# A feed-forward product kept in PSUM until its mix, in a decoder layer on one core

### What is the reference?

```python
def _quantum_transform(hidden, theta, w_real, w_imag):
    imag = w_imag * jnp.sin(theta + hidden * 0.1)
    quantum_phase = jnp.cos(theta) * w_real + jnp.sin(theta) * w_imag
    return hidden + quantum_phase * imag * 0.1
hidden = jnp.einsum('bsd,df->bsf', x, W1) + b1
q = _quantum_transform(hidden, quantum_phases, quantum_weights_real, quantum_weights_imag)
act = jax.nn.relu(q)
return jnp.einsum('bsf,fd->bsd', act, W2) + b2
```

### What was edited?

TensorE adds b1 into the product's PSUM bank with one more matmul per block: the stationary operand holds b1 as high and low parts (8 rows), and the moving operand picks the two rows of the block. ScalarE writes the whole turns of all blocks as int32 straight from PSUM. VectorE's difference and mix read the product from PSUM. A bank is therefore given free by the mix instead of by ScalarE's copy. ROUND_DVE is gone; the slots of the stages move, and the step between the blocks of group 2 is 3 slots instead of 2. Some constants are made at the head.

```diff
-F_STEP = (4, 4, 2, 1)
+F_STEP = (4, 4, 3, 1)
...
-    "f_first": 27, "f_turn": 29, "f_hid": 30, "f_frac": 30, "f_sine": 31, "f_mix": 33, "f_high": 34,
-    "f_low": 35, "f_second": 37,
+    "f_first": 27, "f_whole": 28, "f_frac": 29, "f_sine": 30, "f_mix": 31, "f_high": 32,
+    "f_low": 33, "f_second": 35,
...
-        "x2_high": 71, "x2_low": 72, "f_first": 74, "f_turn": 76, "f_hid": 77, "f_frac": 77, "f_sine": 78,
-        "f_mix": 79, "f_high": 83, "f_low": 81, "f_second": 83, "y_evac": 91, "out_turn": 88, "z3": 91,
+        "x2_high": 71, "x2_low": 72, "f_first": 74, "f_whole": 75, "f_frac": 76, "f_sine": 77,
+        "f_mix": 78, "f_high": 79, "f_low": 80, "f_second": 81, "y_evac": 91, "out_turn": 88, "z3": 91,
...
-        whole = [scr[:, 2560 + 512 * i:3072 + 512 * i] for i in range(2)]
+        whole = [scr[:, 2560 + 512 * i:3072 + 512 * i].bitcast(I32) for i in range(2)]
...
-        ROUND_DVE = (8, 9, 10, 12, 13, 14, 15)
...
-            def f_turn(m):
+            def f_whole(m):
 
                 f = m % FB
                 act.wait_ge(S["fin"], m + 1)
-                if m >= FB:
-                    act.wait_ge(S["al"], m - FB + 1)
-                av(turn[f], f_ps(m), ACT.Identity, bias=tbias[:, f:f + 1], scale=0.1 * INV_TWO_PI) \
-                    .then_inc(S["turn"], 1)
-                if m in ROUND_DVE:
-                    return
-                act.wait_ge(S["turn"], m + 1)
                 if m == 0:
                     act.wait_ge(S["gstore"], 16 * 8)
                 if m >= 2:
                     act.wait_ge(S["frac"], m - 1)
-                av(whole[m % 2], turn[f], ACT.Copy, bias=ROUND).then_inc(S["whole"], 1)
-
-            def f_hid(m):
-
+                av(whole[m % 2], f_ps(m), ACT.Identity, bias=tbias[:, f:f + 1], scale=0.1 * INV_TWO_PI) \
+                    .then_inc(S["whole"], 1)
...
-                av(hid[f], f_ps(m), ACT.Identity, bias=fc[:, 3 * FB + f:3 * FB + f + 1]).then_inc(S["fev"], 1)
...
-                av(turn[m % FB], turn[m % FB], ACT.Sin, scale=-TWO_PI_BELOW).then_inc(S["sine"], 1)
+                av(turn[f], turn[f], ACT.Sin, bias=sbias[:, f:f + 1], scale=TWO_PI_SAFE).then_inc(S["sine"], 1)
...
-                if m not in ROUND_DVE:
-                    dve.wait_ge(S["whole"], sum(k not in ROUND_DVE for k in range(m + 1)))
-                else:
-                    dve.wait_ge(S["turn"], m + 1)
-                    link(ts(whole[m % 2], turn[m % FB], ROUND, None, ALU.add))
-                stt(turn[m % FB], whole[m % 2], ROUND, turn[m % FB], ALU.subtract, ALU.subtract) \
+                dve.wait_ge(S["whole"], m + 1)
+                if m >= FB:
+                    dve.wait_ge(S["mix"], m - FB + 1)
+                stt(turn[m % FB], f_ps(m), 0.1 * INV_TWO_PI, whole[m % 2], ALU.mult, ALU.subtract) \
                     .then_inc(S["frac"], 1)
...
-                stt(hid[f], turn[f], cff[:, f:f + 1], hid[f], ALU.mult, ALU.add).then_inc(S["mix"], 1)
+                stt(hid[f], turn[f], cff[:, f:f + 1], f_ps(m), ALU.mult, ALU.add).then_inc(S["mix"], 1)
...
-                    pe.wait_ge(S["fev"], m - 1)
+                    pe.wait_ge(S["mix"], m - 1)
                 w = slice(f * P, (f + 1) * P)
-                three(f_ps(m), w1_h[:, w], w1_l[:, w], x2_h[:, :], x2_l[:, :], True, True,
+                if m == 0:
+                    pe.wait_ge(S["b1t"], 1)
+                    pe.wait_ge(S["b1c"], 2)
+                mm(f_ps(m), b1t[:, :], view(pick[:, f:f + 1], [[0, GT]]), start=True, stop=False)
+                three(f_ps(m), w1_h[:, w], w1_l[:, w], x2_h[:, :], x2_l[:, :], False, True,
```

More of the change, by code:

```diff
@@ L21 @@
 TWO_PI_BELOW = 6.283185
+TWO_PI_SAFE = 6.283183
 EPS = 1e-5
@@ L48 @@
 MULS = ("mul_ue", "mul_uo", "mul_ve", "mul_vo")
-PER_BLOCK = {"f_first", "f_turn", "f_hid", "f_frac", "f_sine", "f_mix", "f_high", "f_low", "f_second"}
-F_STEP = (4, 4, 2, 1)
+PER_BLOCK = {"f_first", "f_whole", "f_frac", "f_sine", "f_mix", "f_high", "f_low", "f_second"}
+F_STEP = (4, 4, 3, 1)
 LATE = {
@@ L165, in s4d_moe_ffn_decoder @@
         tp, tr = scr[:, 5536:5792], scr[:, 5792:6048]
-        cff, tbias = sb("cff", [P, FB]), sb("tbias", [P, FB])
+        consts = sb("consts", [P, 5 * FB])
+        cff, tbias, sbias = (consts[:, FB * i:FB * (i + 1)] for i in range(3))
+        b1c = consts[:, 3 * FB:5 * FB]
+        b1h = sb("b1h", [P, FB], F32R)
+        b1t, pick = sb("b1t", [2 * FB, P], F32R), sb("pick", [2 * FB, FB], F32R)
         stat = [sb(f"stat{i}", [P, TG, 6]) for i in range(3)]
         mv = [sb(f"mv{i}", [P, TG, 2]) for i in range(3)]
-        ve, rs, nmean, shift = ([sb(f"{n}{i}", [P, TG]) for i in range(4)] for n in ("ve", "rs", "nmean", "shift"))
+        norms = sb("norms", [P, 16 * TG])
+        ve, rs, nmean, shift = ([norms[:, TG * (4 * n + i):TG * (4 * n + i + 1)] for i in range(4)] for n in range(4))
         bank = ctx.enter_context(nc.psum_tensor("bank", [P, 8, 512], F32))
@@ L204, in s4d_moe_ffn_decoder @@
             "oev ot z2 stats2 var2 rstd2 xn2 x2t x2h x2l "
-            "fin turn whole fev frac sine mix ah ahp al fout "
+            "b1h b1c b1turn b1t "
+            "fin whole frac sine mix ah ahp al fout "
             "yev yt z3 stats3 var3 rstd3 res resd")
@@ L507, in gate_rows @@
                 av(gsum[:, GT * i:GT * (i + 1)], gsum_ps[i], ACT.Copy).then_inc(S["gev"], 1)
+            act.wait_ge(S["ffn"], 16)
+            av(b1h[:, :], fc[:, 3 * FB:4 * FB], ACT.Copy).then_inc(S["b1h"], 1)
             def head_gelu(i):
@@ L563, in f_turn @@
                     act.wait_ge(S["frac"], m - 1)
-                av(whole[m % 2], turn[f], ACT.Copy, bias=ROUND).then_inc(S["whole"], 1)
-            def f_hid(m):
-                f = m % FB
-                av(hid[f], f_ps(m), ACT.Identity, bias=fc[:, 3 * FB + f:3 * FB + f + 1]).then_inc(S["fev"], 1)
+                av(whole[m % 2], f_ps(m), ACT.Identity, bias=tbias[:, f:f + 1], scale=0.1 * INV_TWO_PI) \
+                    .then_inc(S["whole"], 1)
             def f_sine(m):
                 act.wait_ge(S["frac"], m + 1)
-                av(turn[m % FB], turn[m % FB], ACT.Sin, scale=-TWO_PI_BELOW).then_inc(S["sine"], 1)
+                f = m % FB
+                av(turn[f], turn[f], ACT.Sin, bias=sbias[:, f:f + 1], scale=TWO_PI_SAFE).then_inc(S["sine"], 1)
             def f_high(m):
@@ L590, in _ @@
                     high(t)
+                if t == 2:
+                    act.wait_ge(S["b1turn"], 1)
+                    av(b1t[:, :], y_ps[0:2 * FB, 0:P], ACT.Copy).then_inc(S["b1t"], 1)
                 if t == 6:
@@ L610, in _ @@
                     f_sine(m)
[L611 to L614, removed]
+                if (m := due("f_whole", t)) is not None:
+                    f_whole(m)
                 if (g := due("y_evac", t)) is not None:
@@ L815, in _ @@
             link(ts(tbias[:, :], rest[:, N:NA], INV_TWO_PI, None, ALU.mult))
-            link(stt(tbias[:, :], fc[:, 3 * FB:4 * FB], 0.1 * INV_TWO_PI, tbias[:, :], ALU.mult, ALU.add))
+            ts(sbias[:, :], tbias[:, :], TWO_PI_SAFE, None, ALU.mult)
+            dve.wait_ge(S["b1h"], 1)
+            nc.vector.tensor_copy(b1c[:, 0:FB], b1h[:, :].bitcast(F32))
+            tt(b1c[:, FB:2 * FB], fc[:, 3 * FB:4 * FB], b1h[:, :].bitcast(F32), ALU.subtract).then_inc(S["b1c"], 1)
+            tt(pick[:, :], ident[0:2 * FB, 0:FB], ident[0:2 * FB, FB:2 * FB], ALU.add).then_inc(S["b1c"], 1)
             def gate_block(n):
@@ L1064, in _ @@
                     second_product(t - LAG)
+                if t == 0:
+                    pe.wait_ge(S["b1c"], 1)
+                    nc.tensor.transpose(y_ps[0:2 * FB, 0:P], b1c[:, :], ident[:, :]).then_inc(S["b1turn"], 1)
                 if 1 <= t <= E:
```

### Where does the old version spend its time?

How to read it: one execution, slowest core, us unless ns; L and a number is a source line. 1 busy time by engine, 2 the same in 40 slices (tenths; PEclk the granted TensorE clock), 3 DMA queues, 4 the chain that set the end, 5 groups by cost and what they waited for, 6 DMA issues and landing times.

```text
span 218.3 us, 2420 instructions
## 1 busy us (share of the span) xinstructions
PE 172.0 (79%) x654; PEld 109.6 (50%) x654; DVE 176.6 (81%) x379; ACT 121.5 (56%) x217; POOL 143.5 (66%) x141
## 2 busy tenths in 40 slices
PE   0774885889999899694999997999977899467640
PEld 0331221134446676182688775888855666245420
DVE  7899999777664479689266999998999877988981
ACT  5589120122324834134579777879546878739732
POOL 7799948457554888438487995999774782062422
PEclk9999596589999999699999999999999699958885
DMA  4970003525066699520000000000000010001002
GB/s 170 415 295 0 2 0 96 97 86 114 0 96 134 183 218 243 180 109 0 0 0 3 0 0 0 0 5 2 0 0 0 2 48 3 0 0 48 2 2 96
DMA packets 6190, 14.45 MB, mean 66 GB/s; under 512 B 512, under 2 KB 640, under 8 KB 5792
## 3 DMA queue, kind: packets, MB, share of 16 engines
q1 hardware_dynamic: 6176, 14.30, 22.9%
HBM read 13.18 MB, written 1.11 MB: 65 GB/s over the span
## 4 chain that ended last, share of the span: by engine, by line
PE 23%; DVE 17%; POOL 10%; issue 9%; ACT 3%; POOLq 0%; ACTq 0%; DVEq 0%
PE bank L966 7%; POOL hb_l L431 7%; PE bank L962 7%; PE bank L963 6%; DVE scr L828 3%; POOL rs L421 3%; DVE stat L750 2%; PE bank L945 2%; DVE tbuf L745 2%; PE bank L970 1%; DVE tbuf L845 1%; DVE ppow L769 1%; DVE scr L769 1%; DVE uv L745 1%; DVE tbuf L838 1%
## 5 line engine op out<-in xcount | busy, mean ns | idle before, releaser
L431 POOL TENSOR_TENSOR hb_l<-scr,hb_h 128x512 fp32r<-128x512 f32 x64 | 90.7, 1429 | 34.6 <-ACT hb_h L547 34.4
L828 DVE SCALAR_TENSOR_TENSOR scr<-bank,gbuf 128x512 f32<-128x512 f32 x64 | 43.5, 684 | 27.3 <-PE bank L966 22.0
L547 ACT ACTIVATE hb_h<-scr 128x512 fp32r<-128x512 f32 x64 | 39.9, 629 | 42.8 <-DVE scr L828 42.3
L421 POOL TENSOR_TENSOR rs<-ve,nhalf 128x4 f32<-128x4 f32 x11 | 13.2, 1201 | 24.6 <-DVE ve L764 24.6
L962 PE MATMUL bank<-xt_h,win_h 128*128 128x512 f32 x64 | 27.5, 430 | 0.0
L966 PE MATMUL bank<-xt_l,win_h 128*128 128x512 f32 x64 | 25.6, 401 | 0.2 <-DVE xt_l L781 0.2
L962 PE MATMUL bank<-hb_h,wout_h 128*128 128x512 f32 x64 | 25.7, 401 | 0.1
L963 PE MATMUL bank<-xt_h,win_l 128*128 128x512 f32 x64 | 25.5, 398 | 0.0
L963 PE MATMUL bank<-hb_h,wout_l 128*128 128x512 f32 x64 | 25.4, 397 | 0.0
L966 PE MATMUL bank<-hb_l,wout_h 128*128 128x512 f32 x64 | 25.4, 396 | 0.0
L938 PE MATMUL bank<-gbuf,pairs 128*32 128x512 f32 x32 | 19.7, 747 | 4.2 <-DVE gbuf L723 4.1
(11 more groups left out here) (183 smaller groups left out, 326.6 us busy)
## 6 DMA issues: line engine op xcount, KB each, us to landing
gbuf<-gates SPq DMA_DIRECT2D x7, 1024.0 KB, 11.8
xs<-in_x_dram SPq DMA_DIRECT2D x1, 1024.0 KB, 5.1
gbuf<-in_w_in_dram SPq DMA_DIRECT2D x1, 1024.0 KB, 7.1
gbuf<-in_w_out_dram SPq DMA_DIRECT2D x1, 1024.0 KB, 10.4
gbuf<-gates SPq DMA_DIRECT2D x2, 512.0 KB, 6.7
out_dram<-scr SPq DMA_DIRECT2D x4, 256.0 KB, 2.5
gbuf<-in_gate_id_dram SPq DMA_DIRECT2D x1, 512.0 KB, 7.9
gbuf<-in_gate_w_dram SPq DMA_DIRECT2D x1, 512.0 KB, 8.7
```

What stands on the lines that cost most here:

```text
L421: tt(rs[o][:, :], ve[o][:, :], nhalf[:, :], ALU.pow).then_inc(s_power[k], 1)
L431: tt(hb_l[:, n % RING, :], gated[n % RING], hb_h[:, n % RING, :].bitcast(F32), ALU.subtract) \
L547: av(hb_h[:, n % RING, :], gated[n % RING], ACT.Copy).then_inc(S["hi"], 1)
L828: stt(gated[n % RING], h_ps[n % HR], 0.0, gate_g[g % NGB][:, e * GT:(e + 1) * GT], ALU.max, ALU.mult).then_inc(S["gated"], 1)
```

### How long did it take before?

| | |
|---|---|
| median of 3 runs | 218.35 us (218.34 to 220.34) |
| the profiled execution's own time | 220.04 us |
| its span in the trace | 218.3 us |
| PE (TensorE matmul) busy | 172.0 us, 79% |
| DVE (VectorE) busy | 176.6 us, 81% |
| ACT (ScalarE) busy | 121.5 us, 56% |
| POOL (GpSimd) busy | 143.5 us, 66% |
| chain that ended last, by engine | PE 23%, DVE 17%, POOL 10%, issue 9%, ACT 3% |

### Faster or slower?

The kernel now needs 3.7% more time.

The changed kernel takes 229.18 us (median of 4 runs, 226.23 to 230.43) against 219.06 us for the kernel before beside it (median of 4, 218.34 to 220.34). The ratio is 1.0368, with a 95% interval of 1.024 to 1.0497: 3.7% slower.

A forecast was written before the change was run, and what follows sets the result against it. TensorE was to bound the kernel while expert blocks run at full rate, VectorE and ScalarE after the last one. Terms +1.8 - 2 - 1.5 - 1 + 0.4 gave -2.3, taken to -2.9 us: 215.4 us, between 211 and 219 us.

The forecast's parts named there:

- a pass follows the one before it by 0.23 us: Feed-forward blocks, 95 to 160 us: one added pass per block, seven or eight blocks there, adding about 1.8 us.
- the first added pass of group 3 lies open, 0.43 us: Last group: its first added pass was counted as exposed, at the lower clock, adding 0.43 us against the gains.
- about 0.68 us each: VectorE's difference and mix, 95 to 160 us: with a PSUM operand both near 0.68 us, some 0.75 us saved a block.
- a forecast of 2.9 us: Whole kernel: net gain, terms summing to -2.3 us, taken to -2.9 with a little less waiting on VectorE earlier.
- the 2 us that were to come from TensorE's wait of 2.2 us: From 160 us on: less waiting behind VectorE's queue for the tokens' low part, 2 us for groups 2 and 3 together.
- the 2.1 us that its terms add up to (1.5 + 1 - 0.4): Last group: 1.5 us from four VectorE roundings, 1 us from shorter chain and closer slots, less 0.4 for the open pass.
- The named way to the other side: Banks held until the mix stop TensorE, VectorE's relief stays hidden: 222.2 us; chance of over 1% slower 0.13.

### Why was the prediction wrong?

**The outcome.** 215.4 us was forecast, between 211 and 219 us, and the kernel became 3.7% slower (229.18 us). The main cause is the shape of the added matmul. Its stationary operand has 8 rows and stands among matmuls of 128. With zeros filled in to 128 rows and the passes, banks and slots as they were (the padded kernel), it took 217.91 us, 0.9902 of the kernel before; with the 8-row passes alone put into the kernel before, that one took 228.81 us, 1.0447.

**The step that failed: "a pass follows the one before it by 0.23 us", eight of them 1.8 us.** This priced one added matmul per feed-forward block. 0.23 us is what a 128-row matmul adds when its weights load under the one ahead. An 8-row pass costs 0.61 us at the full clock: 0.41 us of its own and 0.43 us for the next matmul, where one step of 0.23 us would stand. At the lower clock it costs 1.01 us. The trace shows why: the pass and the 128-row matmul behind it both begin with their weight load (0.18 and 0.19 us), while a weight load among matmuls of equal shape begins 0.2 us ahead of its matmul. The price was taken from a row of another shape. The sum also put the five passes between 160 us and the last group at nothing; two of them (at 181.81 and 186.52 us) stand in the chain that ended last, at 0.41 us again. On such changes of shape the Trainium skill, page "TensorEngine Tiling (Array Packing)", section "Key Properties", says that switching the tiling mode drains the TensorE. The intervals here agree with it, in both directions of the switch, if 8 rows among 128 are such a switch, which no trace here names. The Trainium skill, page "TensorE: Matmul & The Clock Gate", section "Why this matters for your kernels", says that a single matmul with a contraction of 32 takes the same time as one of 128. No run here has 32 rows; the 8-row pass less its weight load takes 0.23 us, as one of 128 does, but its price in this stream was 0.61 us against 0.22 us, and the measurement decides.

**The step on the last group: "the first added pass of group 3 lies open, 0.43 us".** All four lay open. With 8 rows in the last four blocks only and padding in the others, the work from VectorE's last gate on the expert blocks to the end took 41.8 us, and with 8 rows in the other twelve only, 36.6 us. 2.3 us of these 5.2 are the four passes at 0.58 us each; the rest goes with a longer stretch at the lower clock (granted clock 0.65 against 0.81 from 200 us on). After the last expert block the prediction had VectorE and ScalarE set the time; with these four passes the chain that ended last runs through TensorE alone from 193.1 to 206.0 us.

**The gains: near in sum, not in their parts.** The difference on VectorE fell from 1,259 to 681 ns and the mix from 866 to 746 ns, forecast at about 0.68 us each; VectorE's busy time fell by 10.4 us. With the pass at its forecast price (0.22 us in the padded kernel) the change gives 2.1 us (0.0098 of 218.35; by the interval 0.9 to 3.4 us), against a forecast of 2.9 us. But the 2 us that were to come from TensorE's wait of 2.2 us for the low part of the normalised tokens weren't there: the wait was still 1.6 us in the padded kernel and 1.9 us without any pass (1.3 us in the slower changed kernel). The last group gave more than the 2.1 us that its terms add up to (1.5 + 1 - 0.4): from the last gate on, the kernel before took 39.6 us, the one with padded passes in that group 36.6 us. So the net gain came near partly by luck. (The waits and splits are of one execution each.) Without any pass the ratio was 0.9925, which can't be told from the padded 0.9902: no cost of a full-width pass could be measured here.

**The named way to the other side was wrong too.** It had the banks, held until the mix, stop TensorE, with 222.2 us. Held banks are in the padded kernel and in the one without passes, and neither is slower than the kernel before. The time came out on that side by another way.

**What stays open.** How many rows are enough wasn't tried, nor whether it counts that the rows are few or only that they differ from the neighbours'. (In the kernel before, a 128-column matmul behind one of 64 columns also begins together with its weight load, both at 105.26 us; nothing was run on that.) What keeps the lower clock longer after 8-row passes isn't settled. For the first twelve, the 0.39 us by which each 8-row pass exceeds a padded one make 4.7 us of the 7.4 us (of 218.35, give or take 2) by which the kernel with only those twelve at 8 rows stood above the padded one, 1.0241 against 0.9902. In single executions the twelve moved the last gate by 5.2 us there (185.66 against 180.42 us), but by only 2.1 us in the kernel before (180.84 against 178.72 us). The granted clock differed too, and not by the passes: from 140 to 186 us it was 0.92 to 0.93 with these twelve against 1.00 with padded ones, but in the kernel before 1.00 with them against 0.93 without, from 160 to 186 us. How much of the two figures it makes isn't shown.

### What carries over to other kernels?

Here a matmul's price was that of its shape among its neighbours, not of its columns: a small operand slipped in between full ones can expose two weight loads, its own and its neighbour's. Where the operand is prepared once, fill it with zeros to the neighbours' shape; here that cost nothing that could be measured and was worth some 10 us of 229. A good change can be hidden by one badly shaped instruction, so time the new instruction alone in the old kernel before the whole is given up. And an idle row that grows isn't yet the loss: of the 14.6 us that the gate stood idle behind TensorE, up from 5.7 us, 10.7 us were there without the added passes.

### What did the runs show of the hardware that was not expected?

An 8-row matmul of 512 columns took 0.41 us between matmuls of 0.23 us at the full clock and 0.72 us between matmuls of 0.43 us at the lower one, and the 128-row matmul behind it took the same surcharge, about 0.2 us and 0.3 us. Four such passes in the last group came with a granted clock of 0.65 from 200 us on (0.56 and 0.64 in the two kernels with sixteen in all), against 0.74 to 0.81 in the four kernels without them there. The operand read with stride 0 cost nothing: with 128 rows it ran at 0.22 us.
